# An expert layer run in two halves of the tokens, 23 blocks each, with the second half's routing and the first half's gathers placed between blocks

**Profiler page.** How to read it: one execution, slowest core, us unless ns; L and a number is a source line. 1 busy time by engine, 2 the same in 40 slices (tenths; PEclk the granted TensorE clock), 3 DMA queues, 4 the chain that set the end, 5 groups by cost and what they waited for, 6 DMA issues and landing times.

```text
span 417.3 us, 7522 instructions
## 1 busy us (share of the span) xinstructions
PE 296.6 (71%) x2192; PEld 205.7 (49%) x2192; DVE 281.3 (67%) x837; ACT 202.2 (48%) x531; POOL 185.0 (44%) x335
## 2 busy tenths in 40 slices
PE   4996899688846770613899999205797778796685
PEld 3784555455525450602687877103565545454342
DVE  1495999999855923540454454146999999999575
ACT  3553788675442510101465555203575566686442
POOL 6236655554376337472000000377577877455300
PEclk9999799998685955555999999755866888899699
DMA  4940990000010001012122222121000100000002
GB/s 103 273 129 2 401 417 35 2 2 1 2 31 21 1 14 38 25 51 70 39 84 76 79 78 77 38 57 31 13 14 27 28 25 2 2 2 1 2 25 75
DMA packets 27171, 24.95 MB, mean 60 GB/s; under 512 B 5300, under 2 KB 25469, under 8 KB 26621
## 3 DMA queue, kind: packets, MB, share of 16 engines
q1 hardware_dynamic: 25085, 20.28, 15.1%
q0 software_dynamic: 2048, 4.20, 3.5%
HBM read 9.92 MB, written 14.55 MB: 59 GB/s over the span
## 4 chain that ended last, share of the span: by engine, by line
DVE 29%; PE 24%; issue 12%; POOL 12%; ACT 7%; DMA 4%; SPq 2%; POOLq 0%; DVEq 0%; ACTq 0%
POOL expert_rows L943 7%; DVE pr L479 6%; DVE smm L498 6%; DVE mx L445 5%; PE scores_ps L364 4%; ACT pr L426 3%; PE bank L302 3%; DMA xblk<-expert_rows 3%; PE scores_ps L1310 3%; POOL back L1385 3%; PE bank L1292 2%; DVE xs L1420 2%; PE bank L1293 1%; PE bank L1294 1%; ACT pT L390 1%
## 5 line engine op out<-in xcount | busy, mean ns | idle before, releaser
L1385 POOL DMA_INDIRECT back<-expert_outs,back_of x32 | 31.3, 978 | 84.8 <-DMA expert_outs<-ob 76.0
L302 PE MATMUL bank<-ident,pr 128*128 128x128 f32 x320 | 61.8, 323 | 0.9 <-ACT work L417 0.3
L426 ACT ACTIVATE pr<-pr 128x512 f32<-128x512 f32 (+1 forms) x96 | 50.6, 551 | 24.3 <-DVE pr L479 24.1
L390 ACT COPY pT<-bank 128x512 f32<-128x512 f32 (+1 forms) x96 | 47.9, 516 | 18.4 <-PE bank L302 16.8
L445 DVE TENSOR_REDUCE mx<-scores_ps 128x8 f32<-128x616 f32 x64 | 49.2, 791 | 6.0 <-PE scores_ps L364 6.0
L364 PE MATMUL scores_ps<-kbd,work 32*128 32x308 f32 x256 | 38.7, 573 | 20.4 <-DVE pr L479 19.0
L302 PEld LDWEIGHTS bank<-ident,pr 128*128 128x128 f32 x320 | 46.4, 169 | 7.1 <-ACT work L417 5.3
L479 DVE TENSOR_TENSOR pr<-scores_ps,mx 128x512 f32<-128x512 f32 (+1 forms) x96 | 49.6, 571 | 0.1
L498 DVE TENSOR_REDUCE smm<-pr 128x16 f32<-128x1024 f32 x32 | 38.9, 1216 | 3.7 <-ACT pr L426 3.2
L351 PE MATMUL bank<-pT,vbd 128*32 128x128 f32 x768 | 40.0, 313 | 0.8 <-ACT pT L390 0.8
L943 POOL DMA_INDIRECT expert_rows<-xrn,row_of x32 | 31.1, 972 | 19.3 <-DVE row_of L1106 10.3
(11 more groups left out here) (216 smaller groups left out, 653.6 us busy)
## 6 DMA issues: line engine op xcount, KB each, us to landing
expert_rows<-back SPq DMA_DIRECT2D x4, 2048.0 KB, 14.3
xblk<-expert_rows SPq DMA_DIRECT2D x39, 64.0 KB, 1.8
expert_outs<-ob SPq DMA_DIRECT2D x39, 64.0 KB, 1.7
w_sb<-in_L_ffn_w_dram SPq DMA_DIRECT2D x4, 512.0 KB, 5.9
xs<-in_x_dram SPq DMA_DIRECT2D x4, 256.0 KB, 3.7
w_sb<-in_L_ffn_w_dram SPq DMA_DIRECT2D x4, 256.0 KB, 6.5
out_dram<-xs SPq DMA_DIRECT2D x4, 256.0 KB, 2.3
expert_rows<-xrn,row_of POOLq DMA_INDIRECT x32, 2.2
```

The lines of the kernel that those rows point to most:

```text
L302: mm = pe.transpose(ps[:, c0 + P * i:c0 + P * i + P], pr[:, u, P * c:P * c + P], ident[:])
L390: act.copy(pT[:, 4 * P * n:4 * P * n + P * len(chunks)], ps[:, c0:c0 + P * len(chunks)]).then_inc(pT_ready, 1)
L426: act.activation(part, part, ACT.Exp, scale=SCALE).then_inc(exp_done, 1)
L1385: pool.indirect_dma_start(back[:, b, k, :], None, yrow, bass.IndirectOffsetOnAxis(ap=back_of[:, b, k:k + 1], axis=0)).then_inc(gathered[p ...
```

**Starting point.**

| | us |
|---|---|
| three runs | 421.33 (median), 418.91, 422.96 |
| the profiled execution: its time | 419.03 |
| its span, first to last instruction | 417.3 |
| start of the first block's transpose on PE | 194.4 |
| start of the last w2 matmul | 264.1 |
| start of att1's first normalise on ACT | 283.2 |

**Task.**

```python
x = x + tanh(g_xattn[0]) * xattn0(layernorm(x), ctx, wq, bq, wk, bk, wv, bv, wo, bo)
x = x + tanh(g_ffn[0])   * moe(layernorm(x), w1, w2, router_w)      # 8 experts, top 2
x = x + tanh(g_xattn[1]) * xattn1(layernorm(x), ctx, mask, Wq, Wkv)
x = x + tanh(g_ffn[1])   * rwkv_ffn(layernorm(x), W_r, W_k, W_v, mu_r, mu_k)
# moe(h): h is all 2048 tokens
probs = softmax(h @ router_w.T);  w, sel = top_k(probs, 2)
y = silu(h @ w1[e, :256].T) * (h @ w1[e, 256:].T)          # for each expert e
out = sum over the token's two experts of w * (y @ w2[e].T)
```

**Modification.**

1. The tokens are split into two halves of 8 tiles. Each half has its own `expert_rows` and `expert_outs`, its own counts and table, and 2*8 + 8 - 1 = 23 blocks: 46 in all instead of 39.
2. The first half's routing (quarters 0 and 1) lies wholly in att0's slots: (transpose, logits, positions) at slots (8, 9, 10) and (12, 13, 14), counts and `table` at slot 15.
3. Its 16 scatters are spread: two in each slot from 11 to 18, one before the values are built and one at the slot's end.
4. Quarter 2's routing lies at slots 16 to 18. Quarter 3's, `back_rows` of both halves and the second `table` lie between block slots s = 0 to 12. POOL issues the second half's 16 scatters beside the blocks, and SP waits for them before it loads block 23.
5. The first half's results are gathered while the second half's blocks run; its four combines stand behind block slots 33, 37, 41 and 45. att1 starts right behind the blocks. The second half's gathers are issued at slots 0, 2, 4, 6 of att1 and combined at the ends of slots 2, 4, 6, 8. The weights of quarters 2 and 3 are worked out at att1's slots 0 and 1.
6. The w2 result has one PSUM bank (6) instead of two; bank 7 serves the routing. XBUF is 8 instead of 6. SP stores block b before it loads block b+8. PE loads the packed expert numbers from SBUF every eight blocks instead of all at once ahead of the blocks.
7. The set-up stage shares semaphores, with no work changed. The zero fill of `expert_rows` has six DMAs (142 x 128 rows) instead of five (135 x 128).

```diff
+        HB = B // 2
+        NB = 2 * HB + E - 1
...
+                def scatter_in_slot(pool, t, k):
+                    if 11 <= t < 15:
+                        Pool.scatter(pool, t - 11, k)
+                    if 15 <= t < 19:
+                        Pool.scatter(pool, t - 11, k)
...
+                def second_half(pool):
+                    for b in range(HB, B):
+                        for k in range(2):
+                            Pool.scatter(pool, b, k)
...
+                def between(pe, s):
+                    last = NQ - 1
+                    if s == 0:
+                        Tensor.transpose_rows(pe, last)
+                    if s == 2:
+                        Tensor.logits(pe, last)
+                    if s == 4:
+                        Tensor.positions(pe, last)
+                    if s == 6:
+                        Tensor.count(pe, 1)
+                    if s == 9:
+                        Tensor.pack(pe, 1)
...
+                def between(dve, s):
+                    last = NQ - 1
+                    if s == 1:
+                        Vector.columns(dve, last)
+                    if s == 3:
+                        Vector.top_two(dve, last)
+                    if s == 5:
+                        Vector.rows(dve, last)
+                    if s == 6:
+                        Vector.back_rows(dve, 0)
+                    if s == 7:
+                        Vector.table(dve, 1)
+                    if s == 10:
+                        Vector.words(dve, 1)
+                    if s == 12:
+                        Vector.back_rows(dve, 1)
...
-        XBUF, OBUF = 6, 3
+        XBUF, OBUF = 8, 3
...
-                for b in range(NB):
-                    if b + XBUF < NB:
-                        load(b + XBUF, place(b + XBUF))
+                for b in range(XBUF):
+                    load(b)
+                for b in range(ALL):
                     sp.wait_ge(o_ready, b + 1)
...
+                    if b + XBUF < ALL:
+                        load(b + XBUF)
...
-                    if b >= 2:
-                        pe.wait_ge(o_ready, b - 1)
+                    if b >= 1:
+                        pe.wait_ge(o_ready, b)
...
+                def between(dve, s):
+                    if s in (NB + 10, NB + 14, NB + 18, NB + 22):
+                        Vector.combine(dve, (s - NB - 10) // 4)
```

More of the change, by code:

```diff
@@ L1027, in vector, with count @@
[L1027 to L1035 removed]
+                def count(pe, h):
+                    pe.wait_ge(counts_ready, 2 * QH * (h + 1))
+                    if h:
+                        pe.wait_ge(pos_read, NQ)
+                    pe.matmul(counts_ps(h), ones_sq[:], counts[:, h, :], start=True, stop=True
+                              ).then_inc(counts_done, 1)
@@ new lines, in pack, with before_scores @@
+                def pack(pe, h):
+                    pe.wait_ge(expert_ready, h + 1)
+                    pe.matmul(packed_ps(h)[0:1, :], expert_of[:, h:h + 1], octal[:], start=True, stop=True
+                              ).then_inc(packed_done, 1)
+                def before_scores(pe, t):
+                    if t == 0:
+                        return
+                    for k, read in enumerate((xT_read, lg_read, pos_read)):
+                        n = sum(1 for s in SLOTS if s[k] < t)
+                        if n:
+                            pe.wait_ge(read, n)
+                    pieces = (Tensor.transpose_rows, Tensor.logits, Tensor.positions)
+                    for q in range(QH):
+                        for k in range(3):
+                            if SLOTS[q][k] == t:
+                                pe.wait_ge(att0["shifted"], 3 * t)
+                                if (q, k) == (0, 2):
+                                    pe.wait_ge(consts, CONSTS)
+                                pieces[k](pe, q)
+                    if t == COUNT_SLOT:
+                        pe.wait_ge(att0["shifted"], 3 * t)
+                        Tensor.count(pe, 0)
@@ L1201, in banks_read @@
[L1201 to L1211 removed]
+                    dve.tensor_copy(row_of[:, tiles, :], row_f[:, tiles, :]).then_inc(row_ready, 1)
@@ new lines, in after_shift, with after_slot @@
+                def after_shift(dve, t):
+                    if t in (7, 11, 15):
+                        Vector.normalise(dve, (t - 7) // 4)
+                def after_slot(dve, t):
+                    if t in (6, 10, 14, 18):
+                        Vector.join(dve, (t - 6) // 4)
+                    for q in range(QH):
+                        for k, piece in enumerate((Vector.columns, Vector.top_two, Vector.rows)):
+                            if SLOTS[q][k] == t:
+                                piece(dve, q)
+                    if t in (11, 15):
+                        Vector.weights(dve, (t - 11) // 4)
+                    if t == COUNT_SLOT:
+                        Vector.table(dve, 0)
+                    if t == B:
+                        Vector.words(dve, 0)
+                        Vector.columns(dve, QH)
+                    if t == B + 1:
+                        Vector.top_two(dve, QH)
+                    if t == B + 2:
+                        Vector.rows(dve, QH)
+                        Vector.normalise(dve, NQ - 1)
@@ L1278, in transpose_in, with tensor @@
+            def tensor(pe, between):
+                words, expert = {}, {}
                 def transpose_in(b):
```

698 lines of the change are left out of this document (337 added, 361 removed).

**Effect.** New time over old: 0.912, so faster.

| | before | after |
|---|---|---|
| time, median (lowest, highest), us | 420.71 (418.91, 422.96), 4 runs | 383.34 (382.54, 384.67), 4 runs |
| the profiled execution: time, span | 419.03, 417.3 | 383.12, 381.4 |
| mean granted clock of the profiled execution | 0.81 | 0.884 |

The ratio is 0.912 with a 95% interval of 0.908 to 0.916: 9% faster. The forecast was 382 with a range of 369 to 396. It was reckoned from the profiled execution of before (419.03), so as a difference it said 37.0 us; the medians lie 37.4 apart, the two profiled executions 35.9.

A forecast was written before the change was run, and what follows sets the result against it. It took no engine's total as the limit, but a chain through att0, routing, blocks and turn, led by POOL's scatters. From 417.3, -32.9 up to att1 and -4.1 in it gave a 380.3 span, plus 1.7: 382, range 369 to 396.

The forecast's parts named there:

- the burst: att0 slot 13: without eight scatters in a row, DVE's wait of 8.61 us for PE goes, -8.6.
- routing and spread scatters: att0: quarter 1's rows, weights and table ahead of the last sum, +3.9; spread scatters before it, +0.4.
- last sum to first block: From att0's last sum to the first block's transpose: remaining pieces sum to 17.6, taken as 18 against 50.
- 46 slots: Block stage: 46 slots at 1.48 us each, 68.1; SP's queue, needing 1.57 a slot, adds +0.7.
- four combines: Between block slots: each makes PE wait 1.9 us for the w2 eviction with one bank, together +7.6.
- routing between blocks: Block stage: remaining routing placed between block slots costs +6.5, with bounds of 3 and 11.
- ends of the stage: Block stage: first and last slots 6, first loads without row numbers ready 0.6.
- the rest: att1: one combine fewer -2.7, weights +0.6, PE coming warm -2; together -4.1.
- the spread scatters are on the path: Rival, chance 0.12: in att0 each spread scatter costs what the burst's did, 11 x 1.1 less 0.4; time 394.
- waits of 1.9 us drop TensorE's clock: Rival, chance 0.11: in the blocks, about 3 us at half clock behind combine waits; +8 to +12, about 392.
- The gain of 2 us from a warm PE: att1's first slots: PE comes warm instead of at a clock near 0.5, -2, bounds 0 and 3.
- The thin covers: Blocks: first half's gather lands some 5 us before slot 33 asks; second half's last scatter near 184, asked near 188.

The follow-up runs named there:

- e_before_spread: Kernel before, with its first burst of eight scatters (att0 slot 13) made two behind each of slots 13 to 16; 411.76 us, ratio 0.984.
- e_late_combines: Changed kernel with the first half's four combines moved from between the blocks to behind the last block, gathers unmoved; 394.97 us, ratio 0.936.
- e_route_first: Changed kernel with all the second half's remaining routing in one piece behind the first block's transpose, none between blocks; 391.51 us, ratio 0.935.
- e_dense: Changed kernel with the first half's last eight scatters drawn together behind slots 15 and 16, not spread up to 18; 377.76 us, ratio 0.900.
- e_pair_store: Changed kernel with one store for two blocks and six output buffers instead of three; 382.43 us, ratio 0.913.
- e_two_out: Changed kernel with two PSUM banks for the w2 result again from block 11 on; 381.16 us, ratio 0.912.
- e_two_out_pair: Changed kernel with two banks for the w2 result from block 11 on and one store for two blocks; 376.33 us, ratio 0.894.
- e_best: Changed kernel with two w2 banks from block 11, the first half's last eight scatters drawn together and its combines in parts; 373.21 us, ratio 0.890.
- e_split: Changed kernel with each of the first half's combines cut into four parts in four successive slots; 381.90 us, ratio 0.911.

**Why the prediction was right.**

The sum was 382.0 and the run 383.3, and each stage was limited by what the prediction named, but for the plain slots and the clock ahead of att1. In the block stage two terms were too large by 5.0 us together and the rest, slots and ends above all, too small by 5.4, so that 91.9 came so near to 91.5 is partly luck.

| term | predicted | measured | from |
|---|---|---|---|
| last sum of att0 | 140.1 | 140.32 | after |
| of it the burst | -8.6 | -7.7 | e_before_spread |
| of it routing and spread scatters | +4.3 | +3.65, to within 3 | after less e_before_spread |
| last sum to first block | 17.6 (taken 18) | 17.75 | after |
| 46 slots | 68.1, SP +0.7 | 72.5, if each took the 1.575 of the undisturbed ones | after, worked out |
| four combines | 7.6 | 5.0 | e_late_combines |
| routing between blocks | 6.5 | 4.1 | e_route_first |
| packed numbers | 2.0 | 5 x 0.42 = 2.1 | slots 8, 16, 23, 31, 39 of after (mean 1.99) |
| ends of the stage | 6.6 | 8.2 | the remainder |
| blocks, first transpose to last w2 | 91.5 | 91.9 | after |
| turn to att1 | 0.7 | 0.6 | after |
| the rest | -4.1 | -2.6 | after |

- **att0.** Right in place, and in size as far as single executions tell. The rival "the spread scatters are on the path" fell for the sum: eleven scatters at 1.1 us would have been 12, and with the added routing they cost some 4. What it had right in part is that spreading isn't free: the last one stood behind the last rstd and kept PE waiting 6.14 us (e_dense). The sum of 17.6 had this scatter in it, as a fixed part; that it could be moved wasn't seen.
- **The slots.** This step failed. The prediction took the undisturbed slot at PE's 1.48 us and named SP's queue (1.57) as the thing that could stretch it. The slot did become 1.575 us on average, SP's very figure, and e_pair_store and e_two_out show that this is a coincidence: the single bank does it. The prediction knew that with one bank the next w2 matmul waits for the eviction, and used it for the combines alone, while the margin of 0.15 us that it read from the earlier trace rows was too thin for the plain slot as well. The 72.5 of the table counts all 46 slots alike; measured directly are 0.1 us in each of 26 plain slots (e_pair_store against e_two_out_pair).
- **Combines.** The mechanism and the four places were right; the size, 1.9 each, was 1.25. The measured waits are 1.50, 1.00, 1.54 and 1.76. Part of it is D: in after the next product starts 2.51 us behind the start of the combine (222.19 to 224.70), not 2.65, and 2.51 - 0.66 - 0.1 = 1.75 is what the first combine's slot grew by (1.76). The rest is that the slot behind a combine is 0.2 us shorter, probably because there PE has nothing more to wait for that it hasn't waited for already. So the errors in slots and combines are in part one error.
- **Routing between blocks.** 4.1 instead of 6.5, inside the bounds of 3 and 11.
- **Clock.** The rival that waits of 1.9 us drop TensorE's clock was right at one of its places. The waits of 1.50, 1.00 and 1.54 us left it at 1.00, but inside the last one, of 1.76, it fell to 0.50, and the last w2 matmuls took 421 to 577 ns in place of 275. The rival's price, 3 us at half clock behind a wait, was also low: in before, behind the wait of 2.82 us, the clock is 0.50 from 303 to 309. The gain of 2 us from a warm PE in att1's first slots did not come: the granted clock was 0.57 in the first 14 us of att1 before and 0.58 after. PE did not come out of the blocks warm, since the clock had already fallen. Without that gain the forecast of the rest would have been -2.1; it was -2.6. It wasn't the last combine's wait alone: in e_two_out, where that wait is gone, the clock is 1.00 up to 245.4 and 0.50 from 246.0, the start of att1, behind a wait of 1.20 us.
- **The thin covers.** Both held in after: no wait for back ahead of the first combine (it starts at 222.19, straight behind an eviction), and none for the second half's rows. In e_best and e_split, where PE is faster or asks earlier, the gathers' cover was gone.
- **The rules of the Trainium skill.** "SBUF — State Buffer", The "DVE blocks DMA" trap, ties the stall of a POOL-issued DMA to VectorE instructions in a 2-port mode, such as an fp32 copy within SBUF. The prediction put it as a rule for DVE work in general, and so read, it would have made the scatters several times longer. The trace disagrees with that reading: beside a busy DVE they took 954 to 1217 ns, with a median of 960. No trace names the mode of a DVE instruction, so of the rule in its narrow form the runs show nothing. The floor of about 600 ns for a tensor load ("DMA: Bandwidth & Descriptors", Latency and other measured facts) isn't seen either; the six loads took 297 to 568 ns, and the measurement decides:

```profile
L1358 PEldq TENSOR_LOAD <-packed x6: 297/306/568, 159.2 to 230.7; - x6
```

**What to carry to other kernels.**

When a change takes a buffer away, look for every place that used its slack, the plain slot included: a row in which the consumer starts 0.15 us behind the producer says that with one buffer the two will run in step. Work spread over an engine's idle time must still be counted from its last piece, since that is the one somebody waits for; e_dense gave 5.6 us for moving the first half's last eight scatters alone. And in an in-order queue, put the issues of transfers ahead of the instructions that wait for a later result: PE waited 1.6 and 2.6 us in two kernels for gathers behind such a wait, and DVE 8.9 us in a third.

**What the runs showed of the hardware.**

- The same code in att0 ran at different granted clocks in different executions, without any wait in it to explain this. Between 80 and 100 us the mean granted clock was 0.93 in after and 0.75 in e_split, and one slot there took 8.6 us instead of 7.3; in e_pair_store the clock was 0.93 there but 0.83 between 120 and 140 (0.90 in after), where a slot took 9.9 us instead of 8.3. This is the 1.5 to 3 us by which the last sum moves. What sets it stays open.
- The clock falls ahead of att1 however long PE has idled there: in before early in the turn of 18 us (0.76 from 264 to 266, then 0.50), in after in a wait of 1.76 us (0.84 from 248.2 to 248.7, then 0.50), in e_two_out in one of 1.20 us behind two of 0.55. A wait of 1.54 us a few blocks earlier left it at 1.00. In after it then stays at 0.50 up to 261, over att1's first score matmuls. What decides between these waits the runs don't say.
- SP's queue has a longer issue now and then: in e_best one store took 1.29 us to issue where its neighbours took 0.43, and PE waited 0.58 us for a block behind it.

```profile
196.57 1.29 SPq L1347 DMA_DIRECT2D expert_outs<-ob  x1
198.62 0.33 SPq L1341 DMA_DIRECT2D xblk<-expert_rows  x1
198.99 0.43 SPq L1347 DMA_DIRECT2D expert_outs<-ob  x1
```
